# A pre-norm attention block across heads: projections without the rotary turn, transposes out of PSUM, rotating banks, block diagonals laid by transfers

**Profile.** How to read it: one execution, slowest core, us unless ns; L and a number is a source line. 1 busy time by engine, 2 the same in 40 slices (tenths; PEclk the granted TensorE clock), 3 DMA queues, 4 the chain that set the end, 5 groups by cost and what they waited for, 6 DMA issues and landing times.

```text
span 95.0 us, 1565 instructions; the slowest of 8 cores (90.0 to 95.0 us)
## 1 busy us (share of the span) xinstructions
PE 76.3 (80%) x552; PEld 58.5 (62%) x552; DVE 79.0 (83%) x129; ACT 49.2 (52%) x79; POOL 66.3 (70%) x61
## 2 busy tenths in 40 slices
PE   5956499792298489999999488697999998996950
PEld 5945276480285257877786357574778857884840
DVE  4790976500999999999999999999999999779990
ACT  6004549220351988266780999968941966250200
POOL 7892938992481899949998796999900089999100
PEclk9999999999999966999999999999999999999999
DMA  2999978999982085300000000000003012000343
GB/s 34 254 291 285 306 214 91 187 297 341 322 314 81 16 219 85 147 0 0 7 0 0 3 0 3 7 0 0 0 0 110 0 16 101 0 0 35 139 155 112
DMA packets 5719, 9.92 MB, mean 104 GB/s; under 512 B 592, under 2 KB 1104, under 8 KB 5712
## 3 DMA queue, kind: packets, MB, share of 16 engines
q1 hardware_dynamic: 5712, 9.83, 36.2%
HBM read 8.78 MB, written 1.05 MB: 103 GB/s over the span
## 4 chain that ended last, share of the span: by engine, by line
DVE 47%; DMA 17%; issue 16%; SPq 6%; POOL 5%; PE 5%; DVEq 1%; POOLq 0%
DMA x_in<-in_x 17%; DVE kT L572 4%; DVE x_in L580 3%; DVE mx L599 3%; POOL fb_y L184 3%; DVE v_t L587 3%; DVE res_prob L621 3%; DVE v_b L553 3%; DVE q_b L537 2%; DVE mx L594 2%; DVE den L609 2%; DVE qT L566 2%; SPq L221 2%; DVE x_in L632 2%; DVE stat L481 2%
## 5 line engine op out<-in xcount | busy, mean ns | idle before, releaser
L334 ACT ACTIVATE k_diag<-kT 32x512 f32<-32x512 f32 x16 | 10.1, 628 | 4.7 <-DVE kT L572 4.5
L420 POOL TENSOR_TENSOR stat<-stat,minus_half 128x1 f32<-128x1 f32 x8 | 4.8, 597 | 10.7 <-DVE stat L486 10.7
L334 ACT ACTIVATE p_diag<-x_in 32x512 f32<-32x512 f32 x16 | 10.1, 629 | 4.0 <-DVE x_in L632 3.8
L193 POOL TENSOR_TENSOR by_cos<-k_b,cs 128x512 f32<-128x512 f32 x4 | 7.0, 1760 | 4.2 <-DVE k_b L545 4.2
L481 DVE BATCH_NORM_STATS2 stat<-x_in 128x6 f32<-128x512 f32 x4 | 2.8, 694 | 8.4 <-DMA x_in<-in_x 8.4
L755 PE MATMUL q_ps<-wq_hi,xT 128*128 128x512 f32 x16 | 5.4, 416 | 3.4 <-DVE q_b L537 3.4
L775 PE MATMUL f_ps<-two_over_e 128*128 128x128 f32 x30 | 6.1, 387 | 1.1 <-DVE two_over_e L657 1.1
L755 PE MATMUL k_ps<-wk_hi,xT 128*128 128x512 f32 x16 | 5.9, 454 | 1.1 <-ACT xT L311 1.1
L755 PE MATMUL v_ps<-wv_hi,xTv 128*128 128x512 f32 x16 | 5.2, 408 | 1.5 <-DVE v_b L553 1.2
L775 PEld LDWEIGHTS f_ps<-two_over_e 128*128 128x128 f32 x30 | 5.7, 294 | 1.1 <-DVE two_over_e L657 1.1
L841 PE MATMUL s_ps<-k_diag,qT 128*32 128x128 f32 x128 | 5.1, 306 | 1.6 <-DVE qT L566 1.0
(11 more groups left out here) (138 smaller groups left out, 239.2 us busy)
## 6 DMA issues: line engine op xcount, KB each, us to landing
x_in<-in_x SPq DMA_DIRECT2D x4, 256.0 KB, 5.3
fb_y<-in_wkT SPq DMA_DIRECT2D x2, 512.0 KB, 7.0
x_yn<-in_wqT SPq DMA_DIRECT2D x2, 512.0 KB, 10.2
res_prob<-in_wvT SPq DMA_DIRECT2D x2, 512.0 KB, 18.1
x_yn<-in_wfT SPq DMA_DIRECT2D x1, 1024.0 KB, 12.2
fb_y<-in_woT SPq DMA_DIRECT2D x1, 1024.0 KB, 14.4
res_prob<-in_res SPq DMA_DIRECT2D x4, 256.0 KB, 2.9
out<-fb_y SPq DMA_DIRECT2D x2, 256.0 KB, 2.0
```

What stands on the lines that cost most here:

```text
L193: eng.tensor_tensor(halves(scratch[0]), halves(src), angle(t, 0), ALU.mult).then_inc(turned, 1)
L334: last = act.activation(dst[t % 2][quad, r * E:(r + 1) * E], src[quad, :], ACT.Copy)
L420: pool.tensor_tensor(stat[t][:, RSTD:RSTD + 1], stat[t][:, VAR_EPS:VAR_EPS + 1], minus_half[:], ALU.pow).then_inc(pow_done, 1)
```

**Starting point.**

| engine | busy us | share of span |
|---|---|---|
| TensorE matmul | 76.3 | 80% |
| VectorE | 79.0 | 83% |
| ScalarE | 49.2 | 52% |
| GpSimd | 66.3 | 70% |

**Reference program.**

```python
x = x + attn(layernorm(x))          # x: 4 x 1024 x 512, fp32
x = x + ffn(layernorm(x))

def attn(x):                        # 16 heads of 32
    q, k, v = (heads(x @ W.T + b) for W, b in ((Wq, bq), (Wk, bk), (Wv, bv)))
    q, k = rope(q, s), rope(k, s)   # both turned by the angle of token s
    qk = einsum('bshd,bstd->bsht', q, k) / sqrt(32)   # heads against heads of the SAME token
    out = einsum('bsht,bstd->bshd', softmax(qk), v)
    return swapaxes(out, 1, 2).reshape(B, S, E) @ Wo.T + bo

def ffn(x):
    return x @ (sign(W) * mean(abs(W), axis=1)).T + bias
```

**Patch.** The kernel is written anew in these parts:

- Queries and keys are not turned. VectorE transposes each product directly from PSUM into `q_raw`, `k_raw`, and GpSimd adds the bias after it, with a regrouping read, into `qT` and `kT`. Value bias is added by GpSimd after the values are transposed back.
- Four PSUM banks rotate among query, key, value, projection and feed-forward products; scores have two banks. TensorE waits for the transpose that empties a bank at fixed points of its order.
- The scores are shifted and masked by two `scalar_tensor_tensor` instead of an add on the maxima and one subtract. The second norm only subtracts the mean ahead of the transpose; its reciprocal root is applied on the output.
- Weights come in a layout contiguous per partition; three broadcast bias rows, the cosine table and the mask are replaced by one small table. The last input tile is loaded behind the value weights. The staging buffers are no longer shared with later tiles.
- Each block diagonal is laid by four transfers within SBUF of 32 x 512 (64 KB), issued by SyncE in its one order, instead of four ScalarE copies.

```diff
-        stage = {"q": x1_yn, "k": fb_y, "v": res_prob, "o": fb_y, "f": x1_yn}
+
+        stage_q, stage_k, stage_v = (sb(f"stage_{n}", KC * E) for n in "qkv")
...
+        t_ps, o_ps = bank("t_ps"), bank("o_ps")
+        s_ps = [bank(f"s_ps{i}") for i in range(2)]
+        b0, b1, b2, b3 = (bank(f"b{i}") for i in range(4))
+
+
+        q_ps, k_ps, v_ps = [b1, b3, b2, b2], [b0, b2, b1, b0], [b0, b3, b1, b3]
+        projected, alpha_ps = [b0, b2, b1, b0], b3
...
+            def diagonal(t, dst, src, zeroed, src_done, read, ld):
+                sp.wait_ge(src_done, t + 1)
+                if t < 2:
+                    sp.wait_ge(zeroed[t], 1)
                 else:
-                    sp.wait_ge(w_lo_done["v"], PARTS["v"])
-                sp.dma_start(x_res[t % 2], res[t]).then_inc(x_res_ld[t], 16)
+                    sp.wait_ge(read, t - 1)
+                for r in range(QD):
+                    quad = slice(32 * r, 32 * r + 32)
+                    sp.dma_start(dst[t % 2][quad, r * E:(r + 1) * E], src[quad, :]).then_inc(ld[t], 16)
+
+            def keys_diagonal(t):
+                diagonal(t, k_diag, kT, k_zeroed, kT_done, s_mm, k_diag_ld)
+
+            def probs_diagonal(t):
+                diagonal(t, p_diag, probT, p_zeroed, probT_done, o_mm, p_diag_ld)
...
             load_x(0)
+            sp.dma_start(eye[:], ident).then_inc(eye_ld, 16)
+            weight("k", wk, 0)
             load_x(1)
-            sp.dma_start(eye[:], ident).then_inc(eye_ld, 16)
-            weight_head("k", wkT)
+            weight("k", wk, 1)
+            weight("q", wq, 0)
+            weight("q", wq, 1)
             load_x(2)
-            weight_tail("k", wkT)
-            weight_head("q", wqT)
-            weight_tail("q", wqT)
-            row(bk_row, bk, row_ld["k"])
-            sp.dma_start(cs[:].rearrange("p (t c) -> p t c", t=TILES), rope).then_inc(cs_ld, 16)
-            sp.dma_start(off_pair[:], off).then_inc(off_ld, 16)
-            row(bq_row, bq, row_ld["q"])
+            weight("v", wv, 0)
+            weight("v", wv, 1)
             load_x(3)
-            weight_head("v", wvT)
-            weight_tail("v", wvT)
-            row(bv_row, bv, row_ld["v"])
+            sp.dma_start(small[:], consts).then_inc(small_ld, 16)
+            keys_diagonal(0)
             sp.wait_ge(w_lo_done["q"], PARTS["q"])
-            weight("f", wfT, WHOLE, slice(0, KC), w_ld["f"])
+            weight("f", wf)
             sp.wait_ge(w_lo_done["k"], PARTS["k"])
-            weight("o", woT, WHOLE, slice(0, KC), w_ld["o"])
+            weight("o", wo)
+            keys_diagonal(1)
             load_res(0)
             load_res(1)
-            row(fb_row, fb, out_row_ld)
-            row(bo_row, bo, out_row_ld)
+            row(fb_row, fb, fb_ld)
+            row(bo_row, bo, bo_ld)
+            probs_diagonal(0)
+            keys_diagonal(2)
             load_res(2)
             load_res(3)
+            probs_diagonal(1)
+            keys_diagonal(3)
+            probs_diagonal(2)
+            probs_diagonal(3)
...
+            def centre2(t):
+
+                act.wait_ge(var2_done, t + 1)
+                if t < 2:
+                    act.wait_ge(xT_tr, t + 3)
+                else:
                     act.wait_ge(yT_tr, t - 1)
-                normal(yn[t % 2], x1[t], stat2[t], shift2_done[t], yn_done[t])
+                act.activation(yn[t % 2][:], x1[t][:], ACT.Identity,
+                               bias=column(stat2[t], NEG_MEAN)).then_inc(yn_done[t], 1)
...
-            def diagonal(t, dst, src, zeroed, src_done, read, done):
-
-                act.wait_ge(src_done, t + 1)
-                if t < 2:
-                    act.wait_ge(zeroed[t], 1)
-                else:
-                    act.wait_ge(read, t - 1)
-                for r in range(QD):
-                    quad = slice(32 * r, 32 * r + 32)
-                    last = act.activation(dst[t % 2][quad, r * E:(r + 1) * E], src[quad, :], ACT.Copy)
-                last.then_inc(done, 1)
...
+                act.activation(xTv[:].rearrange("p (c j n) -> p c j n", c=2 * KC, j=QD),
+                               xT[t % 2][:].bitcast(F32).rearrange("p (c n j) -> p c j n", c=2 * KC, j=QD),
+                               ACT.Copy).then_inc(xTv_done, 1)
 
...
+            def biased(dst, src, at):
+
+                return pool.tensor_tensor(
+                    dst[:].rearrange("p (j n h) -> p j n h", j=QD, h=H),
+                    src[:].rearrange("p (h n j) -> p j n h", h=H, j=QD),
+                    small[:, at].unsqueeze(1).unsqueeze(1).broadcast_to([P, QD, NA, H]), ALU.add)
+
+            def key_bias(t):
+                pool.wait_ge(k_turned, t + 1)
+                if t == 0:
+                    pool.wait_ge(small_ld, 16)
+                else:
+                    pool.wait_ge(k_diag_ld[t - 1], QD * 16)
+                biased(kT, k_raw, BK).then_inc(kT_done, 1)
+
+            def query_bias(t):
+                pool.wait_ge(q_turned, t + 1)
+                if t >= 2:
+                    pool.wait_ge(s_mm, t - 1)
+                biased(qT[t % 2], q_raw, BQ).then_inc(qT_done, 1)
+
+            def value_bias(t):
+                pool.wait_ge(v_turned_back, t + 1)
+                v = v_t[t % 2][:].rearrange("p (i d) -> p i d", d=D)
+                pool.tensor_tensor(v, v, small[:, BV].unsqueeze(1).broadcast_to([P, PAIRS, D]),
+                                   ALU.add).then_inc(v_done, 1)
...
+            rstd1(2)
+            key_bias(0)
+            rstd1(3)
+            split_lo(pool, "v", 1)
+            query_bias(0)
+            key_bias(1)
+            query_bias(1)
             split_lo(pool, "o")
-            residual(pool, 0)
-            residual(pool, 1)
-            rstd(0, stat2, var2_done, pow2_done, shift2_done[0])
-            residual(pool, 2)
-            rstd(1, stat2, var2_done, pow2_done, shift2_done[1])
-            add_fb(pool, 0)
-            residual(pool, 3)
-            rstd(2, stat2, var2_done, pow2_done, shift2_done[2])
-            add_fb(pool, 1)
-            add_fb(pool, 2)
-            rstd(3, stat2, var2_done, pow2_done)
+            query_bias(2)
+            key_bias(2)
+            value_bias(0)
+            residual(0)
+            residual(1)
+            value_bias(1)
+            key_bias(3)
+            abs_sum()
+            query_bias(3)
+            abs_sum_rest()
+            value_bias(2)
+            value_bias(3)
+            add_fb(0)
+            rstd2(0)
+            residual(2)
+            add_fb(1)
+            rstd2(1)
+            add_fb(2)
+            rstd2(2)
+            residual(3)
+            add_fb(3)
+            rstd2(3)
             finish(pool, 0)
-            add_fb(pool, 3)
+            finish(pool, 1)
...
+            def centre2(t):
+                dve.wait_ge(ag2_done, t + 1)
+                dve.wait_ge(yT_tr, t - 1)
+                dve.tensor_scalar(yn[t % 2][:], x1[t][:], column(stat2[t], MEAN), None,
+                                  ALU.subtract).then_inc(yn_done[t], 1)
...
+            def queries_T(t):
                 dve.wait_ge(q_mm, t + 1)
-                if t == 0:
-                    dve.wait_ge(row_ld["q"], 16)
-                else:
-                    dve.wait_ge(q_r_done[t - 1], 2)
-                dve.tensor_tensor(q_b[:], q_ps[:], bq_row[:], ALU.add).then_inc(q_b_done, 1)
-
...
+            def values_T(t):
                 dve.wait_ge(v_mm, t + 1)
-                if t == 0:
-                    dve.wait_ge(row_ld["v"], 16)
-                else:
-                    dve.wait_ge(vT_done, t)
-                dve.tensor_tensor(v_b[:], v_ps[:], bv_row[:], ALU.add).then_inc(v_b_done, 1)
-
...
+            def maxima(t):
+                dve.wait_ge(s_mm, t + 1)
+                dve.tensor_reduce(mx[t % 2][:], s_ps[t % 2][:].rearrange("p (g h) -> p g h", h=H), AX.X,
+                                  ALU.max).then_inc(mx_done, 1)
 
             def shifted(t):
 
-                b = t % 2
-                s = s_ps[:].rearrange("p (g h) -> p g h", h=H)
-                dve.wait_ge(s_mm, t + 1)
-                dve.tensor_reduce(mx[b][:], s, AX.X, ALU.max).then_inc(mx_done, 1)
+                s = s_ps[t % 2][:].rearrange("p (g c h) -> p c g h", c=2, h=H)
+                m = mx[t % 2][:].rearrange("p (g c) -> p c g", c=2)
                 if t == 0:
-                    dve.wait_ge(off_ld, 16)
+                    dve.wait_ge(small_ld, 16)
                 dve.wait_ge(mx_done, t + 1)
-                m = mx[b][:].rearrange("p (g c) -> p g c", c=2)
-                dve.tensor_tensor(m, m, off_pair[:].unsqueeze(1).broadcast_to([P, PAIRS, 2]),
-                                  ALU.add).then_inc(off_done, 1)
-                dve.wait_ge(off_done, t + 1)
-                dve.tensor_tensor(s, s,
-                                  mx[b][:].unsqueeze(2).broadcast_to([P, 2 * PAIRS, H]),
-                                  ALU.subtract).then_inc(sub_done, 1)
```

(181 more changed lines are left out.)

440 lines of the change are left out of this document (146 added, 294 removed).

**Estimate beforehand.** The prediction took the kernel before as bound first by the loads, then by VectorE to about 73 us, then a tail: 96.8 - 5 (loads) - 9 (VectorE's relief) - 2 (tail) + 4 (diagonals) is 85 us, range 78.5 to 92.

**Effect.** Faster: a run takes 4.3% less time than it did.

The changed kernel takes 92.47 us (median of 4 runs, 91.97 to 95.49) beside 96.86 us for the kernel before (median of 4 on the same chip). The ratio is 0.957, interval 0.952 to 0.962: faster by 4.3%. The run at 95.49 us was in the slower of the chip's two states and is left out of the ratio. The forecast was 85 us, 78.5 to 92, so the direction holds and the size does not. The profiled run spans 90.4 us on its slowest core (core 6), 85.8 to 90.4 over the cores.

What follows compares the result with a forecast made beforehand.

Steps and rivals of the forecast that it cites:

- VectorE bounds the kernel before, and some 20 us leave it: Up to 73 us VectorE's chain bounds after loads; bias adds, mask add, turn, sums and transposes save 21 us, less 1.
- The loads end at 18 us and so give 5: At the front: 4.1 MB at 290 GB/s take 14 us, with start and landing some 18; 5 us gained.
- TensorE then limits: 33 us from 18 us to the last scores, which leaves 9 of the 20: From 18 us to last scores: seven products (3.7 us each), all scores (5.1), two attends (2.2), 33 us; about 9 gained.
- The tail gains 2 us: Tail from about 73 us: 2 us gained, as the second norm no longer waits for the reciprocal root.
- The diagonals by transfers give back 4 us: At the block diagonals: transfers cost 1 us more each than ScalarE's 2.5, second keys' wait behind 2 MB; 4 us lost.
- The way to slower, every diagonal 4 us late: At all eight diagonals: queue blocked, transfers land 4 us late, five not hidden, giving 101 us; slower had chance 0.06.

**Why the prediction had the direction right and the size wrong.**

The kernel went from 96.86 to 92.47 us (ratio 0.957, 0.952 to 0.962); the forecast was 85 us: 5 us from earlier loads, 9 from VectorE's relief, 2 in the tail, 4 given back by the block diagonals. The main cause of the gain's smallness is TensorE's own work right behind VectorE's. The change took 21.0 us off VectorE, which had been the limit (79.0 to 58.0 us busy), but from the first score product to the end TensorE gained only 2.0 us (57.7 to 55.7). It reached the fourth scores 7.1 us sooner, and then took 2.7 us longer than before, with two products moved into a stretch where it is full. The other 2.3 us of the gain are an earlier start of the first scores.

That VectorE was the limit before is shown by two runs: leaving out a third of the output projections (16 matmuls, 3.8 us of TensorE) left the time at a ratio of 1.000, leaving out four small VectorE adds (3.1 us and their waits) took it to 0.977. That TensorE limits behind the fourth scores now: leaving out the same 3.8 us of matmuls in the changed kernel took the ratio from 0.957 to 0.939, with 2.3 us coming back in that stretch.

How little there was to win can be added up. From the first scores on TensorE has eleven products of 2.81 us (1.88 + 0.93 in the chain of waits), four scores and four attends of 1.01, 7.5 of feed-forward, and 2.7 of turns and scale: 49 us. This is an estimate and a low one, as it leaves out the changes from one group to the next. By it the kernel before had 8.5 us of waits in that stretch and the changed one has 6.5; by TensorE's idle time in the traces (mean of eight cores) it is 5.0 and 4.1. So 5 to 8.5 us were all that a relief could bring there.

Point by point:

- *VectorE bounds the kernel before, and some 20 us leave it.* Right, in mechanism and size (21.0 us).
- *The loads end at 18 us and so give 5.* They did: the last input tile landed at 18.2 and 19.1 us in two cores, where it had been 23.6 and 21.3. But the first scores came only 2.3 us earlier (31.2 to 28.9 on the mean). Five products stand ahead of them (two keys, two queries, one value, 14 us), and none can end before the second half of the key weights is there, at 10.4 to 10.9 us. In a core at full clock TensorE was busy for 10.00 of 10 us from 18 to 28 us, and the first scores started at 28.0. So TensorE limits there from 18 us on.
- *TensorE then limits: 33 us from 18 us to the last scores, which leaves 9 of the 20.* Right in kind, and the 33 us came out by luck. In the same core (core 2) TensorE was busy for 33.2 us between 18 us and the fourth scores. But it had some nine products to do and not seven, and each costs 2.81 us and not 3.7, which came from group sums that count overlapping matmuls twice; both make 26 us. That core, in whose trace the forecast was worked out, reached the fourth scores at 55.8 us, where it had been 65.8: the forecast's 5 + 9, less its 4 for the diagonals. But the kernel's time follows its latest core, and in the changed kernel that is another one, which started its first scores at 30.2 us, not 28.0, and the fourth at 58.5. From latest core to latest core it is 7.3 us earlier, on the mean of the eight 7.1 (63.2 to 56.1), where 10 were forecast.
- *The tail gains 2 us.* Wrong, and this is the step that failed by most. From the fourth scores to the end TensorE took 28.5 us where it had taken 25.8: 2.7 us lost where 2 were to be gained, 4.7 of the 7.5 us by which the forecast was off. The forecast counted what stands ahead of the last scores and credited the rest, but the new order puts the last value product (2.81 us) and the scale product (0.5) behind them. TensorE is full there (15.00 of 15 us), so moved work is paid, and the shorter second norm stood beside a full engine. No run put the order back; that these two products make up the 2.7 us is read from their length.
- *The diagonals by transfers give back 4 us.* Wrong as a sum: with all eight laid by ScalarE copies the kernel took 91.75 us, ratio 0.955, the same. Behind the equal time are two costs of 3 us. The early transfers hold the feed-forward weights back until 25.5 us, and the second diagonal lands up to 7.2 us after its issue (core 6) behind 2 MB, as the forecast had named. Eight copies avoid that, reach the third scores 2.8 us sooner, and lose 2.9 us later, when the copies (2.6 us for each diagonal) fill ScalarE (12.70 of 13 us) and delay its output parts and the last scores. With copies for the first two keys' diagonals alone and transfers for the six others the kernel took 89.78 us, ratio 0.928 (0.920 to 0.936). With the transfers issued from ScalarE's queue it took 95.49 us, ratio 0.990: the first diagonal then landed in 8.4 us, beside the weights, and no longer in 2.0 ahead of them.
- *The way to slower, every diagonal 4 us late.* It did not come: besides the second keys' diagonal, and away from the large loads, the transfers of core 6 landed in 1.9 to 3.1 us.

What stays open: how the 2.3 us at the start divide among the smaller loads, the new weight layout and the new order of products, and how much of VectorE's 21 us would have been enough. Neither was run apart. Nor was GpSimd, which is full from 46 to 59 us in the changed kernel. In the kernel with two copies TensorE still idles 2.8 us of its 54.0 us from the first scores on by the traces, and waits 4.8 by the estimate of 49.

**What to carry to other kernels.**

Before crediting one engine's relief, add up what the next engine must do in the same stretch, each operation at the price that the chain of waits shows; the difference to the stretch's length is the most there is to win. Work moved into a stretch where that engine is full is paid there. A small transfer inside a stream of large loads is priced by what is ahead of it in the shared transfer engines and by what it holds up behind it, not by its own 2 us; a queue of its own did not help here. An equal time of two versions can hide two opposite effects: compare marks along the program, not only ends, and a mixed version may take the better half of each.

**What the runs showed of the hardware that was not expected.**

- Four transfers of 64 KB within SBUF landed in 2.0 to 2.1 us each with an idle queue. The Trainium skill (DMA: Bandwidth & Descriptors, Anatomy of one DMA — SWDGE (gpsimd) path) fits a fixed 2.0 us per transfer plus bytes over 436 GB/s, for transfers issued from GpSimd. That is some 2.15 us for 64 KB, an estimate; these, issued from SyncE, agree. Behind 2 MB of weights the same transfers took 5.5 to 7.2 us (core 6; 3.4 to 7.5 over all cores), and 7.9 to 8.8 from the other queue.
- The regrouping ScalarE copy of the value operand became slower when four instructions of 128 x 256, which read runs of eight neighbours, became one of 128 x 1024 that reads every fourth element: 2.11 us per tile against 1.32 us of the four together (group of 16 before, 405 ns each, overlapping).
- GpSimd's add with a regrouping read (32 elements apart) took 1.58 us where its plain add of the same size took 1.29.
- On the slowest core the granted clock was 0.50 (1.2 GHz) between 11.3 and 16 us. Ahead of it TensorE had warm-up matmuls up to 7.5 us, a gap of 1.8 us, two key matmuls, and a gap of 2.0 in which the clock fell. The six key matmuls there took 2.93 us where core 2 took 1.67; that core had gaps of 2.2 and 0.7 us in those places and stayed at 1.00 (2.4 GHz). The slowest core started its first scores at 30.2 us, core 2 at 28.0.
- In the kernel before, a granted clock of 0.50 for 3.4 us behind the first scores, seen in six of eight cores, left the stretch from there to the end as long as in the two cores without it (57.7 to 58.0 us against 57.7): TensorE was not the limit.
